# Layer 2's row term by transposes, leaky relu in one ScalarE function, and a new order of work in a four-layer graph kernel on eight cores

## What was changed

The row term of layer 2 is now two TensorE transposes of a broadcast column of y0, in place of the high and low split on VectorE, the diagonals on GpSimd and two matmuls. ScalarE computes leaky relu as Prelu and then one exponential over both graphs, in place of two exponentials of each graph and a maximum on VectorE. The sum var + eps moves from VectorE to GpSimd, the copy of the edge weights from VectorE to ScalarE, and two VectorE multiplications for inc_b become one. One warm-up matmul is left of 57. The order of all steps and all banks are set anew; the first weights are issued second on the DMA queue, where they came fifth before.

```diff
@@ PLAN (the place of each step in its engine's order; a few rows of about 190, one place for each pair) @@
-    "adj_loaded": [72, 120, 349, 1828, 1957, 3083, 3778, 3821],
+    "adj_loaded": [154, 280, 639, 1149, 1470, 2079, 2132, 2605],
-    "xt_loaded": [168, 541, 847, 1661, 1785, 2954, 3253, 3649],
+    "xt_loaded": [70, 238, 681, 981, 2216, 3713, 4730, 6378],
-    "once_w_0": [397],
+    "once_w_0": [112],
-    "once_w_1": [493],
+    "once_w_1": [322],
-    "once_w_2": [991],
+    "once_w_2": [1512],
-    "once_w_3": [1039],
+    "once_w_3": [2174],
-    "xp": [921, 1965, 2485, 3010, 3274, 3868, 5009, 8685],
+    "xp": [738, 1022, 2140, 3348, 4766, 7935, 9724, 13606],
-    "pxT": [3185, 4787, 6525, 8552, 11739, 13838, 16273, 18881],
+    "pxT": [2494, 4084, 5776, 7846, 10301, 12326, 15405, 17897],
-    "warm_up": [
-        6, 50, 94, 138, 182, 226, 270, 314, 358, 402, 446, 490, 592, 614, 636, 658, 680, 724, 768, 812, 856,
-        878, 1091, 1115, 1138, 1161, 1184, 1566, 1589, 1613, 2113, 2280, 2302, 2307, 2308, 2309, 2312, 2749,
-        2772, 2796, 2819, 2842, 22588, 22611, 22713, 22854, 22877, 22900, 22923, 23617, 23640, 23721, 24450,
-        24473, 24496, 24519, 24542],
+    "warm_up": [0],
...
@@ -330,7 +317,7 @@
          "res3": 2, "y12": 2, "y12_read": 2, "y0": 2, "y0_read": 2, "hid": 2, "hid_read": 2, "hid_relu": 2, "rz": 2,
          "rz_read": 2, "hop1": 2, "hop1_read": 2, "zT": 2, "zT_hi": 2, "zT_lo": 2, "mix": 2, "mix_read": 2,
          "tanh": 2, "deg_inv": 2, "y1": 2, "y1_read": 2, "att": 4, "masked": 4,
-         "rows": 2, "attn": 2, "mv0": 2, "mv1": 2, "mv2": 2, "mv3": 2, "z3_hi": 2, "z3_lo": 2}
+         "rows": 2, "attn": 2, "rstd0": 2, "rstd1": 2, "rstd2": 2, "rstd3": 2, "z3_hi": 2, "z3_lo": 2}
 
 
 def part_of(name):
@@ -375,7 +362,7 @@
 
         ident = sb("ident", [P, P])
         ones = sb("ones", [P, P])
-        minus_half, eps = sb("minus_half", [P, G]), sb("eps", [P, G])
+        minus_half, eps, eps4 = sb("minus_half", [P, G]), sb("eps", [P, G]), sb("eps4", [P, G])
         wts0, wts1 = sb("wts0", [P, W0]), sb("wts1", [P, W1])
         wts2, wts3 = sb("wts2", [P, W2]), sb("wts3", [P, W3])
         wp_f = wts0[:, 0:NC * D].rearrange("p (c d) -> p c d", c=NC)
@@ -404,8 +391,6 @@
         wk12_hi, wk12_lo = sb("wk12_hi", [P, NC, 2 * D], F32R), sb("wk12_lo", [P, NC, 2 * D], F32R)
         wk0_hi, wk0_lo = sb("wk0_hi", [P, NC, D + 2], F32R), sb("wk0_lo", [P, NC, D + 2], F32R)
         ones_r = sb("ones_r", [P, P], F32R)
-        si_hi, si_lo = sb("si_hi", [P, G], F32R), sb("si_lo", [P, G])
-        diag_hi, diag_lo = sb("diag_hi", [P, G, P], F32R), sb("diag_lo", [P, G, P], F32R)
         bk_bc = sb("bk_bc", [P, D])
         vec2 = sb("vec2", [P, 3 * D])
         wqk_f = wts3[:, 0:NC * D].rearrange("p (c d) -> p c d", c=NC)
@@ -463,8 +448,8 @@
         xT2_hi, xT2_lo = sb("xT2_hi", [P, NC, G, P], F32R), sb("xT2_lo", [P, NC, G, P], F32R)
         y12 = sb("y12", [P, G, 2 * D + 1])
         y0 = sb("y0", [P, G, D + 2])
-        sj, sj5 = sb("sj", [P, G]), sb("sj5", [P, G])
-        e_pos, e_neg = late2[:, 2, :, 0:P], late2[:, 2, :, P:]
+        sj = sb("sj", [P, G])
+        e_arg = late2[:, 2, :, 0:P]
         e_exp = wts0[:, G * D:G * D + G * P].rearrange("p (g n) -> p g n", g=G)
         alpha = sb("alpha", [P, G, P])
         row_s, row_r = sb("row_s", [P, G]), sb("row_r", [P, G])
@@ -593,7 +578,10 @@
                 return t[:, :].unsqueeze(1).to_broadcast([P, G, D])
 
             def rstd_of(k, n, p):
-                wait(pool, f"mv{k}_1", n)
+                wait(pool, f"mv{k}", n)
+                pool.tensor_tensor(var_eps[k][:, :], mean_var[k][:, :, 1], (eps4 if k == 1 else eps)[:, :], ALU.add) \
+                    .then_inc(sem(f"rstd{k}"), 1)
+                wait(pool, f"rstd{k}_0", n)
                 wait(pool, f"x{k + 1}_1", p)
                 pool.tensor_tensor(rstd[k][:, :], var_eps[k][:, :], minus_half[:, :], ALU.pow) \
                     .then_inc(sem(f"rstd{k}"), 1)
@@ -630,6 +618,7 @@
                 pool.memset(ones[:, :], 1.0)
                 pool.memset(minus_half[:, :], -0.5)
                 pool.memset(eps[:, :], LN_EPS)
+                pool.memset(eps4[:, :], LN_EPS / 4)
                 pool.memset(y12[:, :, 2 * D:2 * D + 1], 1.0).then_inc(sem("consts"), 1)
                 pool.wait_ge(sem("consts"), 3)
 
@@ -680,16 +669,6 @@
                 pool.tensor_tensor(rz3[:, :, 0:D], rz3[:, :, 0:D], rows(bl_bc), ALU.add).then_inc(sem("r_bias"), 1)
 
 
-            def si_diag_step(n, p):
-                wait(pool, "si_col", n)
-                wait(pool, "si", p)
-                units = ident[:, :].unsqueeze(1).to_broadcast([P, G, P])
-                pool.tensor_tensor(diag_hi[:, :, :], units, value(si_hi[:, :]).unsqueeze(2).to_broadcast([P, G, P]),
-                                   ALU.mult)
-                pool.tensor_tensor(diag_lo[:, :, :], units, si_lo[:, :].unsqueeze(2).to_broadcast([P, G, P]),
-                                   ALU.mult).then_inc(sem("si_diag"), 1)
-
-
             def rstd_0_step(n, p):
                 rstd_of(0, n, p)
 
@@ -738,7 +717,10 @@
 
             def end_rstd_of(g):
                 n, p = PAIRS, PAIRS - 1
-                pool.wait_ge(sem("mv3"), 2 * p + 2 * g + 2)
+                wait(pool, "mv3", n + g)
+                pool.tensor_tensor(var_eps[3][:, g:g + 1], mean_var[3][:, g, 1:2], eps[:, g:g + 1], ALU.add) \
+                    .then_inc(sem("rstd3"), 1)
+                pool.wait_ge(sem("rstd3"), 2 * p + 2 * g + 1)
                 wait(pool, "x4_1", p)
                 pool.tensor_tensor(rstd[3][:, g:g + 1], var_eps[3][:, g:g + 1], minus_half[:, g:g + 1], ALU.pow) \
                     .then_inc(sem("rstd3"), 1)
...
@@ -844,18 +826,29 @@
                 normalise(2, n, x3[p % 2])
 
 
-            def e_both_step(n, p):
+            def e_pre_step(n, p):
                 if p == 0:
                     act.wait_ge(sem("wk12_lo"), 1)
                     act.wait_ge(sem("wk0_lo"), 1)
+                wait(act, "e_exp", p)
                 wait(act, "si", n)
-                wait(act, "e_exp", p)
-                wait(act, "sj5", n)
-                for g in range(G):
-                    si = ps("si", p)[:, g * P:(g + 1) * P]
-                    act.activation(e_pos[:, g, :], si, ACT.Exp, bias=sj[:, g:g + 1])
-                    last = act.activation(e_neg[:, g, :], si, ACT.Exp, bias=sj5[:, g:g + 1], scale=0.2)
-                last.then_inc(sem("e_both"), 1)
+                wait(act, "sj", n)
+                for g in range(G):
+                    last = act.activation(e_arg[:, g, :], ps("si", p)[:, g * P:(g + 1) * P], ACT.Prelu,
+                                          bias=sj[:, g:g + 1], alpha=0.2)
+                last.then_inc(sem("e_pre"), 1)
+
+
+            def e_exp_step(n, p):
+                wait(act, "e_pre", n)
+                wait(act, "alpha", p)
+                act.activation(e_exp[:, :, :], e_arg[:, :, :], ACT.Exp).then_inc(sem("e_exp"), 1)
+
+
+            def edge_w_step(n, p):
+                wait(act, f"adj{p % 2}_loaded", p // 2 + 1, 16)
+                wait(act, "prop", p)
+                act.activation(inc_b[:, :, P:P + 1], adjT[p][:, :, 0:1], ACT.Copy).then_inc(sem("edge_w"), 1)
 
 
             def once_wp_hi_step(n, p):
@@ -1033,8 +1026,8 @@
             def y0_read_0_step(n, p):
                 wait(act, "y0_0", n)
                 wait(act, "hop2_read", p)
-                wait(act, "sj5", p)
-                wait(act, "si_col", p)
+                wait(act, "sj", p)
+                wait(act, "si", p)
                 act.activation(y0[:, 0, :], ps("y0_0", p)[:, 0:D + 2], ACT.Copy).then_inc(sem("y0_read_0"), 1)
 
 
@@ -1126,14 +1119,8 @@
                                   adjT[p][:, :, :].unsqueeze(2).to_broadcast([P, G, NC, P]), ALU.mult) \
                     .then_inc(sem(f"masked_{q}"), 1)
 
-            def var_of(k, n, p):
-                wait(dve, f"mv{k}_0", n)
-                wait(dve, f"rstd{k}", p)
-                dve.tensor_scalar(var_eps[k][:, :], mean_var[k][:, :, 1], LN_EPS / 4 if k == 1 else LN_EPS, None,
-                                  ALU.add).then_inc(sem(f"mv{k}"), 1)
-
             def shift_of(k, n, p):
-                wait(dve, f"rstd{k}", n)
+                wait(dve, f"rstd{k}_1", n)
                 wait(dve, f"x{k + 1}_1", p)
                 dve.scalar_tensor_tensor(out=shift[k][:, :], in0=mean_var[k][:, :, 0], scalar=-1.0,
                                          in1=rstd[k][:, :], op0=ALU.mult, op1=ALU.mult) \
@@ -1156,32 +1143,16 @@
                     .then_inc(sem(f"hid_read_{g}"), 1)
 
 
-            def var_0_step(n, p):
-                var_of(0, n, p)
-
-
             def shift_0_step(n, p):
                 shift_of(0, n, p)
 
 
-            def var_1_step(n, p):
-                var_of(1, n, p)
-
-
             def shift_1_step(n, p):
                 shift_of(1, n, p)
 
 
-            def var_2_step(n, p):
```

(240 more changed lines are left out.)

63 lines of the change are left out of this document (removed), and 193 rows, old and new, of tables (BANK, PLAN).

## The computation

```python
def _L2_gnn_ref(X, A, Wv, bv, aw, ab, Wk, bk):
    Xw = X @ Wv + bv
    sj = Xw @ aw[:d, 0]
    si = Xw @ aw[d:, 0]
    e = jax.nn.leaky_relu(sj[:, None, :] + si[:, :, None] + ab[0], negative_slope=0.2)
    alpha_matrix = A * jnp.exp(e)
    transition = alpha_matrix / (jnp.sum(alpha_matrix, axis=-1, keepdims=True) + 1e-12)
    ...
x = _layernorm(x + _L0_gnn_ref(x, adj, ...))   # tanh attention, 8 heads
x = _layernorm(x + _L1_gnn_ref(x, adj, ...))   # hypergraph convolution, hidden size 512
x = _layernorm(x + _L2_gnn_ref(x, adj, ...))   # the above, then relu of three products
x = _layernorm(x + _L3_gnn_ref(x, adj, ...))   # gate, sigmoid scores
```

## Where the time went without the edit

| quantity | value |
|---|---|
| measured time, median of 3 runs | 262.68 us (262.49 to 265.21) |
| span of the profiled execution, slowest core | 260.8 us (others from 259.5) |
| granted TensorE clock, mean over the span, by core | 0.991 to 0.994 |
| busy: TensorE, VectorE, ScalarE, GpSimd | 245.6, 218.0, 157.7, 124.4 us |
| first 12 warm-up matmuls, from 2.04 us | 5.49 us |
| next 10 warm-up matmuls, from 7.95 us | 2.54 us |
| TensorE and VectorE busy, 100 to 120 us | 19.89 and 18.81 us |
| TensorE and VectorE busy, 220 to 240 us | 19.22 and 17.08 us |
| granted clock from 250 us to the end | 0.82 |
| table load of ScalarE, once in the span | 1.3 us (1283 ns) |

### Its profile

One profiled execution on the slowest core, in us unless ns is written; L12 is line 12 of the kernel. 1 busy time (PEld: TensorE's weight loads), 2 busy tenths in 40 slices (PEclk: granted clock), 3 DMA queues, 4 the chain that ended last, 5 costly groups with the idle time before them and its releaser, 6 DMA issues.

```text
span 260.8 us, 5602 instructions; the slowest of 8 cores (259.5 to 260.8 us)
## 1 busy us (share of the span) xinstructions
PE 245.6 (94%) x1927; PEld 210.6 (81%) x1927; DVE 218.0 (84%) x658; ACT 157.7 (60%) x326; POOL 124.4 (48%) x156
## 2 busy tenths in 40 slices
PE   6899999989999999999999999999999999999970
PEld 5678987878978898899789988988888988867750
DVE  2467689999789978999999879988998995997854
ACT  2266656657658547865685675597456755656641
POOL 1265483831840635474603456176265668462541
PEclk9999999999999999999999999999999999999997
DMA  6999457100100200002003000000300100101011
GB/s 105 269 243 268 146 113 209 45 1 4 41 3 0 63 0 3 1 3 62 0 3 101 4 0 3 0 3 1 82 3 0 41 3 1 40 4 40 21 54 45
DMA packets 9885, 13.20 MB, mean 51 GB/s; under 512 B 769, under 2 KB 7938, under 8 KB 9602
## 3 DMA queue, kind: packets, MB, share of 16 engines
q1 hardware_dynamic: 9858, 12.86, 17.8%
HBM read 10.76 MB, written 2.10 MB: 49 GB/s over the span
## 4 chain that ended last, share of the span: by engine, by line
PE 51%; DVE 21%; issue 11%; POOL 6%; ACT 5%; DMA 3%; POOLq 0%; ACTq 0%; DVEq 0%; SPq 0%
PE psum L1697 29%; PE psum L1709 3%; DMA wts<-in_w 2%; POOL rstd L598 2%; PE psum L1756 2%; DVE stats L1107 2%; PE psum L1901 2%; PE psum L1983 2%; PE psum L1788 2%; DVE att L1124 2%; PE psum L1764 2%; PE psum L2035 2%; DVE zT_lo L1102 1%; DVE hid_stats L1302 1%; DVE inc_b L1472 1%
## 5 line engine op out<-in xcount | busy, mean ns | idle before, releaser
L598 POOL TENSOR_TENSOR rstd<-var_eps,minus_half 128x2 f32<-128x2 f32 x31 | 23.7, 767 | 27.7 <-DVE var_eps L1132 27.3
L1697 PE MATMUL psum<-wk_hi,xT_hi 128*128 128x258 f32 (+1 forms) x64 | 23.5, 367 | 0.0
L1124 DVE TENSOR_TENSOR att<-psum,adjT 128x512 f32<-128x512 f32 x32 | 20.6, 679 | 2.1 <-PE psum L1764 2.1
L786 ACT ACTIVATE x<-res,shift,rstd 128x256 f32<-128x256 f32 x32 | 17.5, 599 | 7.7 <-DVE shift L1138 7.7
L1697 PE MATMUL psum<-wk_hi,xT_lo 128*128 128x258 f32 (+1 forms) x64 | 21.7, 339 | 0.0
L1697 PE MATMUL psum<-wk_lo,xT_hi 128*128 128x258 f32 (+1 forms) x64 | 21.7, 339 | 0.0
L1983 PE MATMUL psum<-ones_r 128*128 128x512 f32 x57 | 18.8, 460 | 2.0 <-DVE ones_r L1526 2.0
L1697 PE MATMUL psum<-w_hi,zT_hi 128*128 128x256 f32 x64 | 18.5, 289 | 0.0
L1697 PE MATMUL psum<-w_hi,zT_lo 128*128 128x256 f32 x64 | 17.9, 279 | 0.0
L1697 PE MATMUL psum<-w_lo,zT_hi 128*128 128x256 f32 x64 | 17.8, 279 | 0.0
L1983 PEld LDWEIGHTS psum<-ones_r 128*128 128x128 f32 x57 | 11.8, 218 | 4.8 <-DVE ones_r L1526 2.0
(11 more groups left out here) (213 smaller groups left out, 886.0 us busy)
## 6 DMA issues: line engine op xcount, KB each, us to landing
xt_in<-in_xt SPq DMA_DIRECT2D x8, 256.0 KB, 5.4
x<-in_x SPq DMA_DIRECT2D x8, 256.0 KB, 3.1
out<-wts SPq DMA_DIRECT2D x7, 256.0 KB, 2.1
vec<-in_v SPq DMA_DIRECT2D x3, 384.0 KB, 7.7
wts<-in_w SPq DMA_DIRECT2D x1, 1028.0 KB, 8.6
wts<-in_w SPq DMA_DIRECT2D x1, 1027.5 KB, 10.9
adjT<-in_adj_t SPq DMA_DIRECT2D x8, 128.0 KB, 4.4
adjN<-in_adj SPq DMA_DIRECT2D x8, 128.0 KB, 4.7
```

The costliest lines, as they stand in the source:

```text
L598: pool.tensor_tensor(rstd[k][:, :], var_eps[k][:, :], minus_half[:, :], ALU.pow) \
L786: act.activation(dst[:, g, :], res[k][:, g, :], ACT.Identity, scale=rstd[k][:, g:g + 1], bias=shift[k][:, g:g + 1]).then_inc(sem(f"x{k + 1 ...
L1124: dve.tensor_tensor(att[p % 2][:, q, :, :, :], ps(f"att_{q}", p).rearrange("p (g c n) -> p g c n", g=G, c=NC), adjT[p][:, :, :].unsqueeze( ...
L1697: last = pe.matmul(dst, a, r, start=b == 0 and j == 0, stop=b == len(lhs) - 1 and j == 2)
```

## Expected

TensorE, busy for 94% of the span, was taken to bound the kernel, with VectorE close behind. Earlier weights 3, warm-ups 5, cold clock -2 and VectorE's relief 6 made 12 us less: 250.5 us, range 245.0 to 258.5.

## Measured

The edit cost 1.3% of the run time.

The changed kernel takes 266.29 us in the median of 4 runs (265.71 to 267.41), against 262.69 us before. The ratio is 1.0133, with a 95% interval of 1.0086 to 1.018: it is slower, by about 3.6 us, where 12 us less were forecast.

A forecast was written before the change was run, and what follows sets the result against it.

The forecast's parts named there:

- The start: Start of the kernel: first weights land about 3 us sooner, warm-ups removed give 5 us, unwarmed clock costs 2 us.
- The middle: Middle stages: VectorE loses about 17 us of 218; TensorE seldom waits there, so only a third counts, 6 us.
- The latency that GpSimd's sum would add to every norm: Every norm: GpSimd takes the sum ahead of each power, which costs some latency; no size given.
- The strongest way to the other side: First 30 us and last pairs at lower clock, plus sixteen ScalarE table reloads of 1.28 us: about 268 us; slower: 0.08.
- The size: Whole kernel: the terms sum to 12 us less, about 250.5 us; chance of faster by over 1% 0.85.

## Review

### Why the prediction was wrong

The main cause of the slowdown is that VectorE's shift of the layer norms was held behind GpSimd's next long instruction. The new order placed such an instruction directly behind rstd. The shift took 571 ns in the mean instead of 210, 17.7 us in all instead of 6.5, and at each norm ScalarE's normalisation, and behind it TensorE's next product of that pair, need it. With GpSimd made to wait for the shift in 19 of 31 norms, and nothing else changed, the shift took 230 ns in the mean and the changed kernel went from 266.3 us to 259.2; with the shift moved to GpSimd it went to 256.9. The same move in the kernel before, where the shift was seldom held, gave 263.7 against 262.6.

- **The start, forecast as 3 us from earlier weights plus 5 from warm-ups removed, less 2 for a cold clock.** The gain came and was not kept. The first product began at 7.23 us (11.68 before), its matmuls 0.21 us apart instead of 0.12. That is the pace of the lower clock, though the clock row of the profile shows 1.00 there. The product of x1 of the first pair began at 28.50 us (35.80 before): 7.3 us ahead, although its shift had just been held for 2.3 us. The same product for the next three pairs began 4.0 us ahead, 2.1 us ahead and then 0.8 us behind the kernel before, on the slowest cores. The steps around it stand in another order, so this shows only where the lead went: between 30 and 90 us, across the stretch of low clock and the shift held from 65.03 to 67.07 us. With the shift on GpSimd the four products began 8.7, 8.6, 7.9 and 5.8 us ahead of before, and that kernel's span is 5.9 us shorter: with nothing held in the shift, most of the early lead is kept.
- **The middle, forecast as 17 us less on VectorE, a third of it counted, 6 us.** This step failed, and twice. First, the relief was not had: VectorE's busy time stayed at 217 us, as the shift alone took 11.2 us back. I took instruction durations of the old order for those of the new one. Second, where the relief was had, it did not show in the time: with the new operations in the old order VectorE was busy for 205.5 us instead of 218.0, and the kernel took 263.1 us, as before. Either the relief was worth nothing, or the longer chains of the same operations cost as much as it gave; the run does not tell which. TensorE was busy for 94% of the span in that run and in the kernel before; that it sets the pace in the middle fits this, as the waits that VectorE's relief could end were few.
- **The latency that GpSimd's sum would add to every norm** was named and not priced. It has no run of its own. In the old order it and the relief together came to nothing that can be measured.
- **The strongest way to the other side, 268 us by a low clock and table loads of ScalarE.** Its time was near, its mechanism half right. The trace has one table load, 1.3 us, as before: Prelu, exponential and tanh need no reload between them here. The clock did fall to 1.2 GHz near 28 us. With 19 warm-ups added the changed kernel took 263.3 us, 3.0 less. But the idle time that brought it about was mostly the held shift: in both runs with little or no holding the dip was gone on all eight cores with the single warm-up matmul, and with the shift on GpSimd the 19 others were worth only 0.7 us, within the spread of the runs. In the last pairs I find no loss from the missing warm-ups: from the last low part of the scores to the end it was 9.2 us on core 2 and 10.0 us on a core of before.
- **The size.** Even with few shifts held, or none, the change gives 3.5 and 5.8 us (259.2 and 256.9), not 12. With the shift on GpSimd TensorE is busy for 13 us less than before (245.6 to 232.7 us), mostly the 56 warm-ups, but the time is only 5.8 us less. This suggests that gaps which the warm-ups had filled are still there, as gaps. Three of its cores, the slowest among them, also ran at the lower clock for 3.4 us near 237 us. How the rest divides between the new order, the clock and other held instructions was not tried.

How the low clock becomes time on eight cores also belongs to this: in one execution one core stayed low for 10 us and ended at 264.0 us, another for 3 us and ended at 259.8, and about 3.2 of these 4.2 us came between them in that stretch. The kernel is as slow as the unluckiest of eight.

The Trainium skill, SBUF — State Buffer, section "SBUF: two separate sides", says that VectorE and GpSimd share one pair of ports to SBUF as an exclusive lock: a VectorE instruction with two inputs in SBUF, or in a two-port mode, and a GpSimd instruction block each other (with two inputs, only if the GpSimd instruction reads SBUF), and the one that starts first keeps the pair to its end. The traces agree for the 15 held shifts: both inputs in SBUF, each ended 0.01 to 0.03 us after the GpSimd instruction that began before it. They do not agree for GpSimd's power, which reads SBUF too: shifts that ran inside one took 151 and 126 ns, as when alone. There the measurement decides.

The Trainium skill, TensorE: Matmul & The Clock Gate, section "What's actually happening", has TensorE's clock at one of two levels, 1.2 or 2.4 GHz, the lower one behind idle time. The trace agrees: on core 3 a granted clock of 1.00 from 20 to 25 us, an idle gap of 2.05 us that ended at 28.50, and then a granted clock of 0.50 from 30 to 35 us and 0.53 from 35 to 40.

### What to carry to other kernels

A tiny instruction between two engines of a critical chain can cost as much as the longest instruction that the neighbour may start just ahead of it, so look at the spread of its durations (here 126 to 2319 ns for the same two columns), not at its usual one. If its end coincides with the end of a GpSimd instruction, let GpSimd wait for it, or do it on GpSimd. And busy time saved on an engine that does not set the pace can be worth nothing: before counting a share of it, find the waits of the limiting engine that it ends.
